# Out-projection residual moved to TensorE and ScalarE, a product pair halved, and the last chunk's weights given buffers of their own

**Profiler page.** How to read it: one execution, slowest core, us unless ns; L and a number is a source line. 1 busy time by engine, 2 the same in 40 slices (tenths; PEclk the granted TensorE clock), 3 DMA queues, 4 the chain that set the end, 5 groups by cost and what they waited for, 6 DMA issues and landing times.

```text
span 3773.0 us, 52607 instructions; the slowest of 8 cores (3755.7 to 3773.0 us)
## 1 busy us (share of the span) xinstructions
PE 2644.1 (70%) x11520; PEld 1356.2 (36%) x11520; DVE 3385.6 (90%) x3355; ACT 2492.6 (66%) x4020; POOL 3451.1 (91%) x1544
## 2 busy tenths in 40 slices
PE   5456647777686777778686876778777876756677
PEld 2112214334342343334343343333433343423445
DVE  2889989999999999999999999999999999999911
ACT  3677765777667766677657766677666776576613
POOL 1999999999999999999999999999999999999900
PEclk8567757899788996889878897989877898768979
DMA  6764333132421324222331324222332224112223
GB/s 120 157 111 101 80 88 94 42 87 69 139 64 47 89 80 127 50 77 67 109 105 41 87 80 125 61 69 82 95 100 55 72 82 132 44 25 64 59 96 123
DMA packets 414758, 320.25 MB, mean 85 GB/s; under 512 B 309856, under 2 KB 332772, under 8 KB 405744
## 3 DMA queue, kind: packets, MB, share of 16 engines
q1 hardware_dynamic: 399664, 293.68, 27.8%
q0 software_dynamic: 14784, 23.20, 4.6%
HBM read 306.66 MB, written 42.75 MB: 93 GB/s over the span
## 4 chain that ended last, share of the span: by engine, by line
DVE 29%; issue 25%; POOL 15%; PE 15%; ACT 7%; DMA 7%; SPq 1%; DVEq 1%; POOLq 0%; ACTq 0%
DVE s_h L969 22%; POOL s_hb L1137 11%; PE p_d L503 11%; DVE s_bd L950 5%; POOL s_bp L1128 4%; PE p_Y L503 4%; ACT p_a L688 3%; DMA s_state<-s_h 3%; DMA s_B<-xd_row 1%; DVEq L93 1%; DMA s_wb<-wout_bf 1%; ACT L688 1%; DVE s_stat L1011 1%; ACT L731 1%; ACT s_u L731 1%
## 5 line engine op out<-in xcount | busy, mean ns | idle before, releaser
L1137 POOL TENSOR_TENSOR s_hb<-s_h,s_B 128x1024 fp32r<-128x1024 f32 x1024 | 2398.2, 2370 | 111.9 <-DVE s_h L969 71.0
L688 ACT ACTIVATE p_a<-s_dl,s_A 128x512 f32<-128x512 f32 x2048 | 1400.1, 688 | 843.6 <-DVE s_h L969 841.6
L503 PE MATMUL p_Y<-s_hb,s_identr 128*128 128x512 f32 x2048 | 915.7, 535 | 727.5 <-POOL s_hb L1137 726.2
L969 DVE TENSOR_TENSOR_SCAN s_h<-p_a,s_state,s_bd 128x512 f32<-128x512 f32 x1152 | 1396.0, 1263 | 32.6 <-DVE s_bd L950 14.3
L969 DVE TENSOR_TENSOR_SCAN s_h<-p_a,s_state,s_bp 128x512 f32<-128x512 f32 x896 | 1081.5, 1262 | 41.0 <-DMA s_state<-s_h 24.4
L1128 POOL TENSOR_TENSOR s_bp<-s_dl,s_B 128x1024 f32<-128x1024 f32 x448 | 1062.1, 2372 | 4.6 <-DVE s_h L969 4.6
L503 PEld LDWEIGHTS p_Y<-s_hb,s_identr 128*128 128x128 f32 x2048 | 399.8, 232 | 1078.1 <-issue 1047.8
L950 DVE TENSOR_TENSOR s_bd<-p_dl,s_B 128x1024 f32<-128x1024 f32 x576 | 683.9, 1205 | 56.8 <-ACT p_dl L709 53.3
L503 PE MATMUL p_d<-s_xbf,s_wz 128*128 128x512 bf16 x1024 | 348.2, 449 | 15.0 <-DMA s_wz<-win_bf 8.6
L503 PE MATMUL p_d<-s_wb,s_u 128*128 128x256 bf16 x2048 | 335.8, 321 | 0.0
L503 PE MATMUL p_d<-s_x1T,s_wk 128*128 128x512 bf16 x1024 | 277.1, 419 | 32.9 <-ACT s_sz L738 30.1
(11 more groups left out here) (78 smaller groups left out, 2013.4 us busy)
## 6 DMA issues: line engine op xcount, KB each, us to landing
s_wz<-win_bf SPq DMA_DIRECT2D x128, 256.0 KB, 2.8
s_B<-xd_row SPq DMA_DIRECT2D x64, 512.0 KB, 5.3
s_wb<-wout_bf SPq DMA_DIRECT2D x32, 1024.0 KB, 5.2
s_wk<-wk_bf SPq DMA_DIRECT2D x64, 512.0 KB, 4.3
s_wb<-wr_bf SPq DMA_DIRECT2D x32, 1024.0 KB, 5.3
s_win<-win_bf SPq DMA_DIRECT2D x112, 256.0 KB, 4.8
s_state<-s_h SPq DMA_DIRECT2D x1024, 1.0 KB, 1.9
s_xm<-xn SPq DMA_DIRECT2D x32, 512.0 KB, 5.9
```

What stands on the lines that cost most here:

```text
L503: return pe.matmul(out, lhsT, rhs, start=first, stop=last, skip_group_check=True)
L688: act.activation(p_a[(g * N + n) % 3][:], s_dl[g % 2][:], AF.Exp, scale=s_A[:, i:i + 1]).then_inc(a_exp, 1)
L969: dve.tensor_tensor_scan(out=h_of(g, p)[:, j, :], data0=p_a[(g * N + n) % 3][:], data1=b_of(g, p)[:, j, :], initial=s_state[:, i:i + 1], o ...
L1137: pool.tensor_tensor(out=s_hb[q % 2][:], in0=h_of(g, p)[:], in1=s_B[p][:], op=OP.mult).then_inc(g_hb, 1)
```

**Timings so far.**

- time, median of 3 runs: 3779.93 us (3770.34 to 3789.82)
- the profiled execution: 3774.98 us, span of its slowest core 3773.0 us
- TensorE matmul: 2644.1 us busy, 70%
- VectorE: 3385.6 us busy, 90%
- ScalarE: 2492.6 us busy, 66%
- GpSimd: 3451.1 us busy, 91%
- granted TensorE clock, mean of the cores: 0.811 to 0.816
- gate of the last tile, behind which the tail begins: 3589.1 us

**Task.**

```
xz = x @ in_proj_w.T; u, z = split(xz)                # 2048 channels each
u  = silu(causal_conv4(u))
x_dbl = u @ x_proj_w.T; dt_in, B = x_dbl[..., :1], x_dbl[..., 1:]     # 16 states
delta = softplus(dt_in * dt_w + dt_b); A = -exp(A_param)
h_t = exp(A * delta_t) * h_(t-1) + delta_t * B_t      # scan over 4096 steps
y = (sum_n h * B + u * D_param) * silu(z)
x = layernorm(x + y @ out_w.T + out_b)
xr, xk = mixes of x and x one step earlier (mu_r, mu_k)
x = layernorm(x + sigmoid(xr @ W_r.T) * (relu(xk @ W_k.T)**2 @ W_v.T))
```

**Modification.** Four things change. In tiles 1 to 4 of every chunk the fifth pair of delta*B, GpSimd's before, is made one half by VectorE and one half by GpSimd. For chunks 0 to 6 the add of x to the out-projection is made by TensorE, as one fp32 matmul with the identity for each 128 steps of a quarter (the first quarter's all after its second half), and ScalarE copies the bank to `s_xm`; VectorE's residual adds stay for the last chunk alone. In tile 5 VectorE's scaled means move behind pair 5, and ScalarE's reciprocal deviation moves ahead of two copies; where VectorE makes pair 4 of delta*B, it does so between the two scans of pair 3. For the last chunk x goes to the buffers of h, and the weights go to buffers that the scans have left (those of h*B, delta*B and B, `s_xbf`, `s_u[0]`), with loads issued from tile 5 of the last chunk on and at the start of the tail. The last chunk's states are no longer saved.

```diff
-def dve_pairs(g):
+def shared(g):
...
-    s_h = [sb(f"s_h{i}", [128, 2, TC], F32) for i in range(4)]
+    s_hall = sb("s_hall", [128, 4, 2, TC], F32)
+    s_h = [s_hall[:, i] for i in range(4)]
...
+    def xm(c):
+        if c < LAST:
+            return s_xm[:]
+        return s_hall[:].rearrange("p i a b -> p i (a b)")
+
+    def out_w(c, q):
+        if c < LAST or q == 3:
+            return s_wb[:]
+        return flat(s_xbf[0][:]) if q == 0 else flat(s_u[0][:, 8 * q - 8:8 * q, :])
+
+    def k_w(c, kt):
+        return s_wk[kt % 2][:] if c < LAST else flat(s_B[kt][:]).bitcast(BF16)
+
+    def r_w(c, q, j):
+        if c < LAST or q == 3:
+            return s_wb[:, j * 256:(j + 1) * 256]
+        if q == 2:
+            return flat(s_xbf[1][:])[:, j * 256:(j + 1) * 256]
+        t = (s_bd if q == 0 else s_bp)[j // 8]
+        return flat(t[:]).bitcast(BF16)[:, j % 8 * 256:(j % 8 + 1) * 256]
+
+    def v_w(c, q):
+        return s_wk[q % 2][:] if c < LAST or q < 2 else flat(s_hb[q - 2][:]).bitcast(BF16)
...
+        def last_loads():
+            for tb in range(NT):
+                t0 = LAST * TC + tb * 128
+                w.wait_ge(g_hb, TILES * NP - 4 + tb + 1)
+                w.wait_ge(d_xm[tb], LAST * 16)
+                sync.dma_start(out=xm(LAST)[:, tb, :], in_=xn[t0:t0 + 128, :]).then_inc(d_xm[tb], 16)
+            w.wait_ge(*full("r", LAST - 1, 3, 1))
+            w.wait_ge(d_wb, wb_v(LAST, 0) - 16)
+            sync.dma_start(out=s_wb[:], in_=wout_bf[3]).then_inc(d_wb, 16)
+            for kt in range(KD):
+                sync.dma_start(out=k_w(LAST, kt), in_=wk2_bf[kt].rearrange("p w a -> p (w a)")
+                               ).then_inc(d_last_k[kt], 16)
+            for q in (0, 1):
+                w.wait_ge(*full("v", LAST - 1, 2 + q, 1))
+                w.wait_ge(d_wk[q], wk_v(LAST, 0) - 16)
+                sync.dma_start(out=v_w(LAST, q), in_=wv_bf[q]).then_inc(d_wk[q], 16)
+            w.wait_ge(v_scan, TILES * N)
+            for q in (0, 1):
+                for way, t in enumerate((s_bd if q == 0 else s_bp)[0:2]):
+                    sync.dma_start(out=flat(t[:]).bitcast(BF16), in_=wr2_bf[q][:, way, :]
+                                   ).then_inc(d_last_r[q], 16)
+            w.wait_ge(*full("z", TILES - 1))
+            sync.dma_start(out=flat(s_xbf[1][:]), in_=wr2_bf[2].rearrange("p w a -> p (w a)")
+                           ).then_inc(d_last_r[2], 16)
+            w.wait_ge(pe_sum, TILES * NP)
+            for q in (2, 3):
+                sync.dma_start(out=v_w(LAST, q), in_=wv_bf[q]).then_inc(d_last_v[q - 2], 16)
...
             def save(p):
-                if live(c):
+                if 0 <= c < LAST:
...
-            if m == 1 and live(c - 1):
+            if m == 1 and 0 <= c - 1 < LAST:
...
-            if live(c - 1):
+            if c == LAST and m == 5:
+                w.wait_ge(d_cast_o, 16 * 16)
+                w.wait_ge(*full("z", LAST * KE - 1))
+                sync.dma_start(out=out_w(LAST, 0), in_=wout_bf[0]).then_inc(d_last_o[0], 16)
+                w.wait_ge(*full("out", LAST - 1, 3, 1))
+                for q in (1, 2):
+                    sync.dma_start(out=out_w(LAST, q), in_=wout_bf[q]).then_inc(d_last_o[q], 16)
+            if c == NCH and m == 0:
+                last_loads()
+            if c == NCH and m == 4:
+                w.wait_ge(*full("out", LAST, 3, 1))
+                w.wait_ge(d_wb, wb_v(LAST, 1) - 16)
+                sync.dma_start(out=s_wb[:], in_=wr2_bf[3].rearrange("p w a -> p (w a)")
+                               ).then_inc(d_wb, 16)
+            if 0 <= c - 1 < LAST:
...
         def out_proj(c, q, h):
             bk, done = claim("out", c, q, h)
-            w.wait_ge(d_wb, wb_v(c, q))
+            if c < LAST:
+                w.wait_ge(d_wb, wb_v(c, q))
+            elif q < 3:
+                w.wait_ge(d_last_o[q], 16)
+            else:
+                w.wait_ge(d_wb, wb_v(c, 0))
             w.wait_ge(v_gate, (c + 1) * KE)
             for tb in (2 * h, 2 * h + 1):
                 dst = bk[:, tb % 2 * 256:tb % 2 * 256 + 256]
-                mm(dst, s_sel4[:, q * 128:(q + 1) * 128], s_outb[:], True, False)
+                mm(dst, s_sel4[:, q * 128:(q + 1) * 128], s_outb[:], tb == 2 * h, False)
                 yield 0.25
                 for e in range(KE):
                     i = mm(dst, s_u[c % 2][:, e, tb * 128:(tb + 1) * 128],
-                           s_wb[:, e * 256:(e + 1) * 256], False, e == KE - 1)
-                    if e == KE - 1 and tb == 2 * h + 1:
-                        i.then_inc(done, 1)
+                           out_w(c, q)[:, e * 256:(e + 1) * 256], False, c == LAST and e == KE - 1)
                     yield 0.5
+                if c == LAST and tb == 2 * h + 1:
+                    i.then_inc(done, 1)
+            if c < LAST and q:
+                yield from out_plus_x(c, q, h)
+            elif c < LAST and h:
+                yield from out_plus_x(c, 0, 0)
+                yield from out_plus_x(c, 0, 1)
+
+        def out_plus_x(c, q, h):
+            for tb in (2 * h, 2 * h + 1):
+                w.wait_ge(d_xm[tb], (c + 1) * 16)
+                i = mm(bank("out", c, q, h)[:, tb % 2 * 256:tb % 2 * 256 + 256], s_ident[:],
+                       xm(c)[:, tb, q * 256:(q + 1) * 256], False, True)
+                if tb == 2 * h + 1:
+                    i.then_inc(full("out", c, q, h)[0], 1)
+                yield 2
...
+            else:
+                w.wait_ge(d_last_k[kt], 16)
...
+            elif q < 3:
+                w.wait_ge(d_last_r[q], 32 if q < 2 else 16)
+            else:
+                w.wait_ge(d_wb, wb_v(c, 1))
...
+            if 1 <= m <= 4 and 0 <= c - 1 < LAST:
+                total += 8
...
+        def write_back(c, q, h):
+            w.wait_ge(*full("out", c, q, h))
+            dst = xm(c)[:, 2 * h:2 * h + 2, q * 256:(q + 1) * 256]
+            src = bank("out", c, q, h)[:].rearrange("p (a b) -> p a b", a=2)
+            act.activation(dst, src, AF.Copy).then_inc(read_sem("out", c, q, h), 1)
...
+                if n == 2 and 0 <= c - 1 < LAST and 2 <= m <= 5:
+                    write_back(c - 1, m - 2, 1)
...
             if 0 <= g + 1 < TILES:
                 delta_psum(g + 1)
+            if post and m == 5:
+                rstd(0, c - 1)
             if ahead and 5 <= m <= 7:
                 u_copy(c + 1, 2 * m - 8)
                 u_copy(c + 1, 2 * m - 7)
-            if post and m == 5:
-                rstd(0, c - 1)
             for n in range(12, 16):
                 exp(n)
                 i = n - 12
+                if n == 13 and 0 <= c - 1 < LAST and 1 <= m <= 4:
+                    write_back(c - 1, m - 1, 0)
                 if post and m == 5:
...
+            if shared(g) and p == 4:
+                dve.tensor_tensor(out=s_bd[0][:, 0, :], in0=p_dl[:], in1=s_B[p][:, 0, :],
+                                  op=OP.mult).then_inc(v_bd, 1)
+            else:
+                dve.tensor_tensor(out=s_bd[p % 2][:],
...
+                if q - 4 < LAST * KE * NP:
+                    w.wait_ge(d_state[(q - 4) % NP], ((q - 4) // NP + 1) * 16)
...
-            if live(oc):
+            if oc == LAST:
                 residual(oc, oq, 1)
...
             if on:
-                scans(g, 3)
+                scans(g, 3, (0,))
+                if dve_products(g) == 5:
+                    times_b(g, 4)
...
             if on:
-                if dve_pairs(g) == 5:
-                    times_b(g, 4)
                 scans(g, 4)
-            if m == 5 and live(c - 1):
-                mean_scaled(0, c - 1)
             if m == 0 and live(c - 2):
                 mean_var(1, c - 2)
             if on:
                 scans(g, 5)
+            if m == 5 and live(c - 1):
+                mean_scaled(0, c - 1)
             if m == 0 and live(c - 2):
                 mean_scaled(1, c - 2)
-            if live(c - 1) and 1 <= m <= 4:
+            if c - 1 == LAST and 1 <= m <= 4:
                 residual(c - 1, m - 1, 0)
...
+            if shared(g) and p == 4:
+                pool.tensor_tensor(out=b[:, 1, :], in0=s_dl[g % 2][:], in1=s_B[p][:, 1, :],
+                                   op=OP.mult).then_inc(g_b, 1)
...
-                if dve_pairs(g) == 4:
+                if pool_first(g) == 4:
```

More of the change, by code:

```diff
@@ L25 @@
 ND = 3
+LAST = NCH - 1
 SLOTS = [(c, m) for c in range(-1, NCH + 1) for m in range(KE)] + [(NCH + 1, 0), (NCH + 1, 1)]
@@ L34, in live, with dve_products, dve_before, pool_first @@
     return 0 <= c < NCH
-def dve_pairs(g):
+def shared(g):
+    return 1 <= g % KE <= 4
+def dve_products(g):
+    return 5 if 1 <= g % KE <= 12 else 4
+def dve_before(g):
+    return 4 * g + 12 * (g // KE) + min(max(g % KE - 1, 0), 12)
+def pool_first(g):
     return 5 if 5 <= g % KE <= 12 else 4
-def dve_before(g):
-    return 4 * g + 8 * (g // KE) + min(max(g % KE - 5, 0), 8)
+def pool_before(g):
+    return 4 * g - 8 * (g // KE) - min(max(g % KE - 5, 0), 8)
```

(94 more changed lines are left out.)

**Forecast.** The prediction took GpSimd to bound the middle, with VectorE nearly as full, and the tail to be one chain. Middle 32, tail weights 38 and clock 12 us summed to 82 us, giving 3698 us, range 3660 to 3732.

**Outcome.** New time over old: 0.9757, so faster.

The changed kernel took 3689.76 us in the profiled execution, against 3774.98 us for the profiled one before: 85 us less. The ratio to the kernel before is 0.9757, 95% interval 0.9717 to 0.9797. The median of all its runs is 3708.8 us (3689.76 to 3747.86). The spans of its cores run from 3655.0 to 3687.8 us, those of before from 3755.7 to 3773.0 us.

The account below looks back on a forecast made before the run.

Parts of the forecast that it names:

- GpSimd's half pair: Tiles 1 to 4 of each chunk: GpSimd sheds half a delta*B pair, 1.2 us a tile, 38 us over 32 tiles.
- The middle as a whole: From the first chunk's start to the tail: lighter GpSimd and VectorE work saves 32 us in all.
- that cap: In the middle, a saving counts only if GpSimd and VectorE both lose work; VectorE shrinks 0.7 us a tile; 32 us credited.
- The weights of the tail: In the 184 us tail, weight loads that nothing overlaps total 38 us; loading them earlier saves all 38 us.
- The clock: In the tail's out-projection, the granted clock may rise sooner without gaps: 12 us credited, the least sure term.
- The strongest way to the other side: Late x matmuls delay ScalarE's decays, VectorE stalls 3 us in 28 tiles; with low tail clock, about 3785 us; slower 0.02.

**Why the prediction was right, and where its terms were not.**

**The outcome and its main cause.** The kernel got 85 us faster, where 82 were forecast (3698 us against a measured 3690). Two causes carry it. GpSimd sets the pace of the middle, and it was given less to do: with the halved delta*B pair whole again the kernel took 3706.5 to 3720.3 us, 17 to 30 us more, and in chunks 1 to 6 the loss lay in tiles 1 to 4, the tiles of that pair. And in the tail TensorE no longer waits for weights: with the out-projection's weights alone loaded late again it took 3720.0 to 3722.6 us, 30 to 33 us more, all of it in the tail.

**GpSimd's half pair: right cause, price too high.** The forecast took half of 2.370 us, 1.2 us a tile and 38 us over 32 tiles. A product of 512 columns took 1.28 to 1.29 us, not half of the 2.37 us that 1024 columns take: two of them cost 0.2 us more than one whole. That leaves 1.1 us a tile, 4.3 us a chunk. Taking the halving back cost 3.5 us a chunk in chunks 1 to 6. The Trainium skill, page "GPSIMD Engine Reference", section "3.1 Elementwise — side-by-side cycle accounting", gives about 2.6 cycles for each element of a two-input operation at 1.2 GHz; by it 512 elements less save 1.11 us, an estimate, and the trace agrees with 1.09 us (2.37 less 1.28).

**The middle as a whole: too small by 14 to 19 us.** The forecast held that a saving counts only if both engines lose work. So it credited 32 us for the whole middle, without giving the working, less than the 38 us of the half pair, since VectorE's saving was the smaller one, and gave tile 5 no price of its own. (It also counted nine adds a chunk where there are eight: tile 1 loses one, not two.) The last gate moved 45.8 us on the slowest cores and 51.4 us as a mean of the cores, and a chunk of chunks 1 to 6 lost 6.5 us. Summed over GpSimd's instructions in the traces of all cores, such a chunk was 427.8 us of work and 7.6 us of idle time before, and 423.6 and 5.3 us after. So the step that failed is that cap: GpSimd's own saving of 4.2 us counted whole, and the relief of the other engines counted for another 2.2 us, by which GpSimd's idle time fell. The undone parts, each beside the same cores of the changed kernel, say the same. The pair whole gave GpSimd 4.2 us a chunk of work back, with 0.6 us less idle time, and the chunk got 3.5 us longer. The add of x back on VectorE, and tile 5's old order, left GpSimd's work alone and added 1.8 and 0.9 us of idle time, and the chunk got 1.7 and 1.0 us longer.

These three make 6.2 of the 6.5 us, but tile by tile they do not simply add up. Tile 3, shorter by 1.0 us, lost all of it with either the pair whole or the add back, so there both had to shrink, as the forecast held of all tiles. Tile 2 lost 1.2 and 0.3 us, tile 4 lost 0.5 and 1.3 us, and in tile 5 VectorE's 2.0 us wait for the reciprocal deviation alone made 1.1 us. The 1.4 us of tiles 8 to 15 came back in none of them. The new place of pair 4 may be part of that, which is not shown: VectorE's wait for its own product before the next scan stands in the kernel before (core 5, 900 to 3080 us) and is gone after.

```profile
DVE s_h L969 <- DVE s_bd L950: 10.6, 33, 0.7
```

**The weights of the tail: a chain share taken for a wait.** The forecast took off 38 us for weight loads "that nothing overlaps", from the shares of the chain that ended last. Only 23 us were waits of TensorE. Its waits in the kernel before (core 1, the slowest; in each line the total in us, how often, the longest), first in the out-projection's stage (3589.9 to 3666.6 us), then in the stage of key, receptance and value products (3680.9 to 3759.7 us):

```profile
PE p_d L503 <- DMA s_wb<-wout_bf: 15.2, 3, 5.1
```

```profile
PE p_d L503 <- DMA s_wb<-wr_bf: 5.0, 3, 1.7
PE p_d L503 <- DMA s_wk<-wk_bf: 2.6, 2, 1.7
```

In the first stage the three gaps of 5.1 us are as long as the loads, as nothing else was left to run. In the second the five loads on the chain add up to 23.9 us, but TensorE waited 7.6 us for them. The chain shows only the transfer that released the next matmul, and leaves out what ran beside it. Chain and timeline of TensorE over the same load, in the kernel before:

```profile
3719.38 4.89 DMA s_wb<-wr_bf
3724.26 0.14 issue
3724.40 7.16 PE p_d L503 x64
```

```profile
3719.08 3.66 PE L503 MATMUL p_d<-s_wk,s_kk 128*128 128x256 bf16 x32
3724.40 7.15 PE L503 MATMUL p_d<-s_wb,s_x1T 128*128 128x256 bf16 x64 [1.66 <-DMA s_wb<-wr_bf]
```

While the 4.89 us load is under way, 32 value products of 3.66 us run nearly all beside it: the gain of loading earlier is the 1.66 us that TensorE waited. The stage went from 78.8 to 70.0 us. This stage's loads were not put back alone, so that its gain comes from them is read from the waits and not tested.

**The clock: rightly counted, about as large as forecast.** On the slowest core the out-projection's matmuls took 61.5 us before (16.4, 14.3, 16.4 and 14.4 us for the quarters, at a clock of 0.59 to 0.68 each) and 46.1 us after, 15.4 us less where 12 were credited. As a mean of the cores it was 10.3 us: 53.7 us before, from 49.2 to 61.5, and 43.5 us after. Stretches of the slowest core before, with the granted clock third from the end: the gap behind the first quarter, the start and the end of the second quarter, and the gap behind it:

```profile
3607.00:3610.00 3.00, 0.00 (x0) 0.00 (x0) 1.85 (x5) 0.00 (x0) 0.00 (x0) 1.00 1.01 381
3612.00:3620.00 8.00, 8.00 (x33) 4.59 (x32) 0.00 (x0) 0.00 (x0) 0.00 (x0) 0.50 0.00 0
3622.00:3625.80 3.80, 3.80 (x31) 2.71 (x28) 0.49 (x2) 0.00 (x0) 0.00 (x0) 1.00 0.00 0
3626.00:3630.00 4.00, 0.00 (x0) 0.00 (x0) 1.34 (x3) 0.00 (x0) 0.00 (x0) 1.00 0.75 262
```

The clock is still at 1.00 while TensorE stands in the gap, at 0.50 (1.2 GHz) when the next quarter starts, and back at 1.00 (2.4 GHz) before that quarter ends. It was so on every core: the 24 quarters behind a gap were at 0.50 to 0.57 in their first 2 us and at 1.00 in their last 2. After the change it starts low once and stays at full from the second or third stretch of 11 to 12 us on, as nothing interrupts the matmuls. With the gaps put back the quarters took 11.6 to 16.5 us at 0.58 to 0.85, and as a mean of the cores the matmuls took 12.6 us more, so the gaps had held the clock down, by an amount that differed from quarter to quarter. The Trainium skill, page "TensorE: Matmul & The Clock Gate", section "HAM oscillation — how this bites in real kernels", describes this: a wait for DMA between runs of matmuls lets the clock fall, and the next run starts at the lower level. The trace agrees in this stage. In the stage behind it the slowest core, with waits of 1.7 us at most, stayed at 1.00 before and after; the other cores had waits of up to 3.1 us and 0.94 to 1.00 before.

On the slowest cores the tail sums to 15.2 + 7.6 + 15.4 = 38.2 us, of 39.4 us. The forecast's 50 us for it were 11 too many and its 32 us for the middle 14 too few. That the total came so close is luck: two misses of opposite sign.

**The strongest way to the other side did not come, though its mechanism is there.** It was that ScalarE, waiting in order for the late x matmuls, would make the decays late and VectorE stall 3 us in each of 28 tiles. ScalarE did wait: here it stands 4.98 us before a copy-back in tile 1 (kernel after, core 3; start, us, instruction, idle time before it):

```profile
1847.88 0.69 ACT L815 ACTIVATE p_a<-s_dl,s_A 128x512 f32<-128x512 f32 x1 [0.48 <-DVE s_hall L1112]
1853.56 0.60 ACT L877 ACTIVATE s_xm<-p_d 128x512 f32<-128x512 f32 x1 [4.98 <-PE p_d L596]
```

VectorE's waits for decays came to 14 to 23 us in five chunks, 3 to 5 us a chunk instead of 3 us a tile, and with the add of x back on VectorE and the copies gone from ScalarE they fell to 4 to 7 us while the kernel took 7 us longer. The copies are not the only cause of these waits: with them in place and tile 5's old order they were 6 to 16 us. That they cost little is read from GpSimd, whose idle time fell from 7.6 to 5.3 us a chunk although VectorE now waited: it had work queued for that time. How much of the 5.3 us goes back to late decays is not shown.

**What to carry to other kernels.**

Before a load is priced from the chain of waits, look at what its consumer did meanwhile: the price is that engine's own idle time, here 7.6 us of 23.9 us. Where two engines are both nearly full, split the fuller one's time into work and idle time: here a cut of its work counted whole, 4.2 us a chunk, and relief of the others only as far as its idle time shrank, 2.2 us. Gaps between runs of matmuls are worth closing for the matmuls behind them as well: on the slowest core three gaps of 5.1 us took 15.2 us and 15.4 us more through the clock, and on the mean core the clock's part was 10.3 us.

**What the runs showed of the hardware.**

GpSimd's product of two fp32 inputs costs 1.28 us for 512 columns and 2.37 us for 1024, so about 2.1 ns a column and 0.2 us each time. VectorE's product with one input in PSUM behaves alike: 0.667 us for 512 columns and 1.205 us for 1024. One half of a product on each engine thus cost 0.1 us on GpSimd and 0.06 us on VectorE more than half of the whole one.
